# The plan of the next chunk loaded inside the second layer, and a shorter loop over 48 columns

## The edit

The three loads of the next chunk's entry (expert, plan, count of weight pieces) stand in `down`, behind the third of its six blocks and ahead of the transposes that follow it, instead of behind `down`. The two dummy semaphore increments (`settle`) behind `down` go; the waits stay there. The loop of `up_rest` over the 48 columns had seven passes of one piece; now the pieces 1 to 6 are done in two passes of three, and piece 7 stands alone behind the loop. The `stop` flag of a group now stands on its last piece alone.

```diff
-                def step(j):
+                def step(j, first=False, last=False):
                     for f in range(FK):
 ...
-                        first = isinstance(j, int)
                         mm(o, wbufs[:, ws], x_hi, start=first, stop=False, skip_group_check=True)
                         mm(o, wbufs[:, ws], x_lo, start=False, stop=False, skip_group_check=True)
-                        mm(o, wbufs[:, ws_lo], x_hi, start=False, stop=not first, skip_group_check=True)
-
-                step(0)
-                with pe.Fori(1, DK) as j:
-                    step(j)
+                        mm(o, wbufs[:, ws_lo], x_hi, start=False, stop=last, skip_group_check=True)
+
+                step(0, first=True)
+                with pe.Fori(0, (DK - 2) // 3) as part:
+                    for i in range(3):
+                        step(part * 3 + (1 + i))
+                step(DK - 1, last=True)
 
             def down(c, w, last=False):
 ...
+                following = None
 ...
                         if not last:
+                            if k == 2:
+                                following = entry_of(c + 1)
                             turn4(c + 1, k + 2)
+                return following
 ...
+            def entry_of(c):
+
+                e = pe.value_load(chunk_at[0:1, ds(c, 1)], min_val=0, max_val=NE * CPE - 1) // CPE
+                plan = pe.value_load(plans[0:1, ds(e, 1)], min_val=0, max_val=PLAN ** 2 * 4 - 1)
+                need = pe.value_load(chunk_ups[0:1, ds(c, 1)], min_val=FK, max_val=NE * PIECES)
+                return e, plan, need
 ...
-                down(c, half_of(c))
-                e = pe.value_load(chunk_at[0:1, ds(c + 1, 1)], min_val=0, max_val=NE * CPE - 1) // CPE
+                e, plan, need = down(c, half_of(c))
                 w = e % 2 * WB
-                plan = pe.value_load(plans[0:1, ds(e, 1)], min_val=0, max_val=PLAN ** 2 * 4 - 1)
                 pe.wait_ge(gelu_done, c * FK + 2 * FK)
-                settle(pe)
-                weights_ready(chunk_ups, c + 1)
+                pe.wait_ge(e_lo_done, need)
                 with pe.If(plan % 4):
                     up_rest(c + 1, w)
                 up(c + 1, w, BASE)
```

## The program it belongs to

```python
h = x @ W.T + b                                   # graph layer, added over the edges
x = x + segment_sum(norm[:, None] * h[col], row)
...
for e in range(8):
    cw = sum(where(topk_idx == e, topk_w, 0.0))
    y = gelu(flat @ w1[e].T + b1[e])              # first layer, 1024 -> 512
    y = y @ w2[e].T + b2[e]                       # second layer, 512 -> 1024
    out = out + y * cw[:, None]
x = x + layernorm(out + hidden_states)
```

## The kernel as it stood

| what | value |
| --- | --- |
| median of 3 executions | 682.91 us (678.44 to 683.08) |
| profiled execution: time, span | 680.03 us, 678.0 us |
| TensorE matmuls busy | 569.6 us (84%) |
| VectorE busy | 487.5 us (72%) |
| ScalarE busy | 247.7 us (37%) |
| share of TensorE in the chain that ended last | 70% |
| share of "issue" in that chain | 4% |

### One profiled run, no edit

The page is one execution under the profiler, slowest core; times in us unless marked ns, Lnnn a source line. Parts: engine busy times, 40 slices in busy tenths (PEclk is TensorE's granted clock), DMA queues, the critical chain, the costliest instruction groups (busy, mean ns, idle before and its releaser), DMA issues.

```text
span 678.0 us, 13080 instructions
## 1 busy us (share of the span) xinstructions
PE 569.6 (84%) x3944; PEld 319.7 (47%) x3945; DVE 487.5 (72%) x1301; ACT 247.7 (37%) x374; POOL 204.2 (30%) x200
## 2 busy tenths in 40 slices
PE   1698999989999999996787999999999988999400
PEld 0243455445454455554573555555555645555100
DVE  8998977876408589889877859595859591473387
ACT  4332433333317134344442434343434340321280
POOL 2740000000000135656455434353525351051231
PEclk9999999999979999999597999999999986999755
DMA  5693000000003634344664959696978784053879
GB/s 201 232 371 151 3 1 1 1 1 3 1 2 129 245 125 155 129 181 156 166 221 157 257 207 242 224 234 231 225 240 215 250 215 157 0 98 122 204 238 270
DMA packets 35052, 106.14 MB, mean 157 GB/s; under 512 B 8979, under 2 KB 9392, under 8 KB 34993
## 3 DMA queue, kind: packets, MB, share of 16 engines
q1 hardware_dynamic: 24912, 73.86, 29.1%
q0 software_dynamic: 8896, 27.38, 19.3%
q10 hardware_dynamic: 1184, 4.20, 1.8%
HBM read 71.75 MB, written 33.67 MB: 155 GB/s over the span
## 4 chain that ended last, share of the span: by engine, by line
PE 70%; DVE 20%; issue 4%; DMA 2%; ACT 2%; DVEq 1%; POOL 0%; POOLq 0%; ACTq 0%; SPq 0%
PE ps L1747 6%; PE ps L1748 6%; PE ps L1881 6%; PE ps L1882 6%; PE ps L1883 6%; PE ps L1843 5%; PE ps L1844 5%; PE ps L1845 5%; PE ps L1671 4%; PE ps L1672 4%; PE ps L1673 4%; PE ps L1825 3%; PE ps L1598 3%; PE ps L1617 3%; DVE wbufs L1149 2%
## 5 line engine op out<-in xcount | busy, mean ns | idle before, releaser
L606 POOL DMA_INDIRECT acc_rows<-work,ids_out x24 | 52.2, 2176 | 132.4 <-DVE work L1472 132.4
L513 POOL TENSOR_TENSOR work<-work 128x1024 f16<-128x1024 f32 x9 | 19.2, 2130 | 223.3 <-ACT work L872 223.3
L1843 PE MATMUL ps<-rows_and_counts,wbufs 128*128 128x336 f16 (+1 forms) x256 | 75.3, 299 | 8.6 <-issue 4.7
L1747 PE MATMUL ps<-wbufs,rows_and_counts 128*128 128x512 f16 x200 | 75.8, 379 | 0.5 <-DVE wbufs L1252 0.5
L1748 PE MATMUL ps<-wbufs,rows_and_counts 128*128 128x512 f16 x200 | 75.8, 379 | 0.0
L1844 PE MATMUL ps<-rows_and_counts,wbufs 128*128 128x336 f16 (+1 forms) x256 | 75.3, 299 | 0.0
L1845 PE MATMUL ps<-rows_and_counts,wbufs 128*128 128x336 f16 (+1 forms) x256 | 75.2, 299 | 0.0
L1881 PE MATMUL ps<-wbufs,rows_and_counts 128*128 x192 | 73.3, 382 | 1.4 <-issue 1.3
L1882 PE MATMUL ps<-wbufs,rows_and_counts 128*128 x192 | 73.3, 382 | 0.0
L1883 PE MATMUL ps<-wbufs,rows_and_counts 128*128 x192 | 73.1, 381 | 0.0
L1425 DVE SCALAR_TENSOR_TENSOR wbufs<-stage,wbufs 128x1024 f16<-128x1024 f32 x56 | 67.1, 1216 | 6.5 <-ACT wbufs L899 5.6
(11 more groups left out here) (311 smaller groups left out, 1154.0 us busy)
## 6 DMA issues: line engine op xcount, KB each, us to landing
stage<-wst_in SPq DMA_DIRECT2D x72, 512.0 KB, 6.1
acc_rows<-work SPq DMA_DIRECT2D x10, 512.0 KB
x_rows<-work SPq DMA_DIRECT2D x10, 512.0 KB
t<-x_in SPq DMA_DIRECT2D x1, 4096.0 KB, 14.2
wbufs<-b_in ACTq DMA_DIRECT2D x8, 512.0 KB
wbufs<-acc_rows SPq DMA_DIRECT2D x8, 512.0 KB, 6.7
t<-x_in SPq DMA_DIRECT2D x1, 3072.0 KB, 10.2
t<-x_in SPq DMA_DIRECT2D x1, 2048.0 KB, 7.7
```

The lines of the kernel that those rows point to most:

```text
L1747: mm(o, ct_hi[:, cs], hs[:, at:at + HALF], start=(m == 0), stop=False, skip_group_check=True)
L1843: mm(o, wbufs[:, ds(w + ws, P)], x_hi, start=(j == 0), stop=False)
```

## On the chip

The edit saved 1.7% of the run time.

The changed kernel takes 669.02 us (median of 4 executions, 668.18 to 669.89), the kernel before beside it 680.67 us (678.44 to 683.08). The ratio is 0.983, with a 95% interval from 0.981 to 0.986: 1.7% faster, 11.65 us by the medians. The span of the profiled execution falls from 678.0 to 667.1 us.

What follows compares the result with a forecast made beforehand. TensorE was taken to bound the kernel where the change acts. Boundaries 4 us, less 2 us for loads in `down`, plus 2 us from the loop gave 4 us off 682.91 us: 679 us, range 675 to 683.5.

Steps and rivals of the forecast that it cites:

- That TensorE bounds this part, and that its savings reach the end: Where the change acts, TensorE's matmuls carry the chain of waits; the whole 4 us moves the end, since the closing work follows.
- That 0.5 us of each boundary would stay as the price of the branch, so that 0.7 us goes: Between `down` and the first layer: 1.20 us of issue, of which 0.7 us can go, perhaps 4 us in all.
- That boundaries which end with a copy of VectorE (L1410) would keep part of their wait: Between `down` and the first layer: boundaries ending with L1410 may keep part of their wait, so perhaps 4 us go.
- That the loads would cost 0.3 us a chunk in the middle of the second layer: In `down`: the moved loads cost 0.3 us a chunk, 2 us in all, judged from the loop's head.
- That the shorter loop saves 2 us: 48-column loop, one chunk: seven issue gaps of 3.3 us become about three of 1.3 us, 2 us gone.
- The way to a slower kernel, a stall in the middle of the second layer: Loads stall TensorE over 1.2 us in `down`, the boundary also waits on L1410: 688 us; slower by over 1%, chance 0.05.

## Looking back

### Why the prediction was wrong: the loads' price could be hidden whole

The main cause of the 11.65 us, worth about 7 us of them: three register loads on TensorE's instruction stream, about 0.9 us each, stood where little work was queued ahead of them, behind six transposes that take 0.34 us. Now they stand behind matmuls of 512 columns, which cover them. With only the loads put back behind the second layer the kernel took 675.97 us instead of 669.02, and 7.5 us of gaps ahead of the first layer came back. The shorter loop over the 48 columns gave about 2.5 us. With only the dummy semaphore increments put back it took 669.93 us and no gap returned; while the loads stood behind the second layer, the increments or the order of the third load and a wait took 1 to 2 us of gaps.

- **That TensorE bounds this part, and that its savings reach the end.** Right. The time from the last transposes to the first layer fell by 8.6 us over the six boundaries without the 48-column part, and the last second layer began 11.5 us earlier, of which 1.2 us stood ahead of the change and are chance; the span is 10.9 us shorter.
- **That 0.5 us of each boundary would stay as the price of the branch, so that 0.7 us goes.** This step failed, and it is the largest. From the transposes to the first layer it took 1.70 us at a plain boundary and now takes 0.34 us, the length of the transposes: nothing stays. The 0.49 us of a pass in the 48-column loop was taken for the price of any branch. It isn't: with the loads moved, the branch between the layers costs no visible time, behind matmuls of 512 columns at 0.22 us each. In the loop the matmuls follow each other at about 0.1 us, and a pass of thirty-six of them in the changed kernel still shows 0.50 us; why was not tested. With the loads put just one step ahead of the branch, behind the last block of the second layer, the kernel shows the other side: its gap ahead of the first layer is about 0.5 us and it took 671.39 us, which fits loads that had used up the queued work.
- **That boundaries which end with a copy of VectorE (L1410) would keep part of their wait.** Failed. The two boundaries so labelled in the kernel before, 1.89 and 2.15 us, fell to 0.33 us as the others did. The instruction that ended a wait is inferred by the profile, and here it was one that ended during the gap. Only the boundary with the 48-column part, whose first matmul does wait for the last piece of the rows, kept its 1.6 us.
- **That the loads would cost 0.3 us a chunk in the middle of the second layer.** Failed. The transposes right behind the loads come no later, and the round after them follows 2.95 to 3.00 us behind where other rounds take 2.92 or 2.93: 0.02 to 0.08 us a chunk, about 0.3 us over seven. The 1.40 us at the head of the loop was a poor model. Two loads and a jump stand there behind matmuls of 336 columns at 0.14 us each, not 512 columns at 0.22 us; that this makes the difference was not tested.
- **That the shorter loop saves 2 us.** Nearly right: its stretch fell from 13.2 to 10.7 us, and its gaps of issue from 3.3 to 0.8 us. The shorter loop alone, in the kernel before, took 678.81 us against 679.96, which the executions can't tell from no change.
- **The way to a slower kernel, a stall in the middle of the second layer.** The mechanism exists, but three loads are too few. With six loads at the same place a gap of 1.5 us opened there in each chunk and the kernel took 686.04 and 692.58 us. The first layer still began 0.33 us behind its transposes, so the second half of this way, a longer wait at the boundary, didn't come.

In the sum, 4 us at the boundaries should have been 8.6, and 2 us of cost in the second layer should have been about 0.3. With the 2.5 us of the loop that makes 10.8 us. The Trainium skill, "Advanced Engine Details and Errata", section "Sequencer Loop", describes an order that fits this: the sequencer pushes an engine instruction into a queue, and starts executing a control instruction in its own microcode. The traces agree with it if the register loads count as control instructions: three loads behind 512-column matmuls delay the matmuls behind them by under 0.1 us, and six by about 2.1 us. The same section adds that other engine instructions can be read and queued while the microcode executes; six transposes behind the six loads, which use none of the loaded values, still came 1.5 us late.

### What to carry to other kernels

In this kernel the register loads cost TensorE only what the work queued ahead of them didn't cover, so try such loads behind long instructions, and some blocks ahead of their use: three blocks ahead no gap was left, and one step ahead of the branch 0.5 us. Price such a move by the whole gap from start to start, and check that the place has room: here three loads vanished and six did not. An "issue" gap, or a wait put down to an instruction that ended during the gap, is a candidate for this; moving the loads alone shows whether it is one.

### What was not expected of the hardware

- One more load costs TensorE about 0.9 us when nothing covers it: with six loads instead of three behind the second layer it took 4.30 us instead of 1.59 us from the transposes to the first layer.
- With six loads there, the idle gaps of 3.7 to 3.9 us ahead of the first layer were followed by twelve to twenty matmuls of 336 columns at 0.28 us instead of 0.14 us, at a granted clock of 0.50 (422 to 427 us), the lower level. That cost 1.6 to 2.8 us in each of the six first layers without the 48-column part, 12.1 us in all. With three loads there, behind gaps of up to 1.6 us, the matmuls of the same six layers went at 0.14 us from the start.
- A short gap can be followed by the lower clock too. With six loads in the middle of the second layer, gaps of 1.5 or 1.6 us stood in all seven chunks. In one of them the matmuls behind the gap went at 0.43 instead of 0.22 us for 3.5 us, at a granted clock of 0.52.
